# Two pairs of token tiles in attention, and which tile of the first pair goes first

## The chip, the cores and the metric

The kernel runs on all eight cores of one Trainium2 chip. Each core computes 256 tokens of the output (half of one of four batches) and exchanges nothing with the others, so a core repeats what it needs of the other half of its batch. The metric is the device time of the slowest core, in microseconds (us). On each core TensorE (PE) multiplies and transposes, VectorE (DVE) and ScalarE (ACT) do elementwise work and reductions, GpSimd (POOL) does some small steps, and SyncE (SP) issues DMAs. Matmul results lie in PSUM, eight banks of 128 x 512 floats.

## The reference, cut to what matters

A decoder of two layers, each of three sublayers with a residual and a layer norm. The change lies in the first sublayer, causal attention with rotary positions over 512 tokens, 16 heads of 32 features:

```python
x = _layernorm(x + _L0_attn_ref(x, L0_attn_Wqkv, L0_attn_Wout), axis=-1)
...
q = q * cos + rotate_half(q) * sin
k = k * cos + rotate_half(k) * sin
scores = jnp.einsum('bhqd,bhkd->bhqk', q, k) * scale
scores = jnp.where(causal[None, None], -jnp.inf, scores)
attn = jax.nn.softmax(scores, axis=-1)
out = jnp.einsum('bhqk,bhkd->bhqd', attn, v)
return out @ Wout.T
```

Behind it come a mixing sublayer, a feed-forward network with 4-bit weights (unpacked by DVE while attention runs), linear attention, a state-space scan with a gate, and a second feed-forward network.

## The kernel before, in words

The 512 tokens are four tiles of 128. For each tile PE makes q, k and v. `turn_heads(tt)` transposes q and k of tile `tt` (32 transposes, L396, into PSUM banks 4 to 7); ACT and DVE copy the results out (L587, L693). Tile 3 is turned late, inside the attention loop at step 2.

Attention proper works in *units* of one token tile and one pair of heads: 4 tiles by 8 pairs, 32 units. A unit of tile 2 or 3 is *long* (384 or 512 columns of scores, each head in a bank of its own: 0 and 1), a unit of tile 0 or 1 is *short* (both heads share bank 2). The list `UNIT` takes the first two tiles of `TILES` in turns over the eight pairs, then the other two. A unit `u` passes through a pipeline, and every engine's program is written step by step, in this order within a step on PE:

1. scores of unit `step` (L442) and the causal mask (L447);
2. weighted values of unit `step - 4` (L478): 12 matmuls for tile 2, 8 for tile 1;
3. where a tile ended three steps ago, `spread_inverses` (L489): 16 small matmuls that spread 1/sum over the rows, into bank 5 for the first and third tile of `TILES`, into bank 2 for the second and fourth;
4. where a tile ended seven steps ago, its output projection (L109 to L111);
5. transposes of the probabilities of unit `step - 2` (L458): 6 for tile 2 (banks 3 and 4), 4 for tile 1 (bank 5).

A short unit's second head is scored after item 2. DVE takes the row maxima (L731 for a long unit, twice; L736 for a short one, once) and, in each step, does a third of the unpacking of a weight piece (L870, L874, L877), sometimes a copy of transposed probabilities (L741) and a part of the output weight (L774). ACT takes the exponentials (L618), copies transposed probabilities (L627 for long, L631 for short) and the spread inverses (L646), in the order exponentials, inverses, probabilities.

Ahead of a tile's first unit PE waits for the turned heads of all tiles up to it: `wait_turned` puts eight waits for each such tile on PE's queue, so 16 for tile 1, 24 for tile 2, 32 for tile 3, 8 for tile 0. Each is an instruction of its own, whether or not it is long satisfied.

`first_plan` gives each use of a bank its number in the order of the steps; a writer waits until the use ahead of it was read. When a tile is done, it is normalized, and the next sublayer's transposes take the tiles in the order of `TILES`.

Of the kernel before, what the change touches and what calls it, by code (L numbers as in the profile page):

```python
# [162 lines left out]
def turn_tokens(k, pe, plan, name, layer, tiles):  # L163

    def turn(f, tile):
        return k.nc.tensor.transpose(plan.psum((name, f))[:, tile * P:(tile + 1) * P],
                                     k.x[:, tile, f * P:(f + 1) * P], k.ident[:])

    last = len(tiles) - 1
    for f in range(NE):  # L170
        plan.wait_free(pe, (name, f))
        for i in range(last):
            if f == 0:
                wait_normed(k, pe, layer, i)
            turn(f, tiles[i])
    wait_normed(k, pe, layer, last)
    for f in range(NE):
        plan.filled(turn(f, tiles[last]), (name, f))
# [5 lines left out]
STACK = P // HD  # L184
GROUPS = H // STACK
PAIRS = H // 2
TILES = [1, 2, 3, 0]
UNIT = [(tile, pair) for two in (TILES[:2], TILES[2:]) for pair in range(PAIRS) for tile in two]
UNITS = len(UNIT)

# [10 lines left out]
def ended(u):  # L201

    if 0 <= u < UNITS and UNIT[u][1] == PAIRS - 1:
        return UNIT[u][0], TILES.index(UNIT[u][0])
    return None
# [759 lines left out]
def scan_loads(k, sp):  # L965
    d = k.d

    for j in range(2):
        k.r_plan.wait_full(sp, ("S", UNIT.index((TILES[-1], 2)), j))
    sp.dma_start(k.s_w_in[:], d["s_w_in"]).then_inc(k.s_w_in_in, 16)  # L970
# [5 lines left out]
def scan_input(k, pe, t):  # L976
    plan = k.s_plan
    if t == 0:
        pe.wait_ge(k.s_w_in_in, 16)
        pe.wait_ge(k.s_ctx_in, 16)  # L980
    plan.wait_free(pe, ("in", t))
    for c in range(CT):
        done = k.nc.tensor.matmul(plan.psum(("in", t)), k.s_w_in[:, c, t * P:(t + 1) * P], k.s_ctx[:, c, :],
                                  start=c == 0, stop=c == CT - 1)
    plan.filled(done, ("in", t))
# [34 lines left out]
def scan_tensor(k, pe):  # L1020
# [30 lines left out]
    def mixing_product(lt):  # L1051
        plan.wait_free(pe, ("ym", lt))
        for i in range(NE):
            if lt == 0:
                plan.wait_released(pe, ("xT1", i))
                k.r_plan.wait_released(pe, ("aT", i))
            done = nc.tensor.matmul(plan.psum(("ym", lt)), k.m_xT[:, i, lt * P:(lt + 1) * P], k.m_aT[:, i, :],  # L1057
                                    start=i == 0, stop=i == NE - 1)
        plan.filled(done, ("ym", lt))
# [19 lines left out]
    for t in range(1, NE):  # L1079
        scan_input(k, pe, t)  # L1080
    turn_tokens(k, pe, plan, "xT1", 0, TILES)
    mixing_product(0)
# [1058 lines left out]
```

## Time and profile before

| what | value |
|---|---|
| median of 3 runs (lowest, highest) | 500.69 us (499.87, 503.94) |
| profiled execution, its own time | 499.95 us |
| span of its slowest core | 498.1 us |
| attention loop on PE, first scores to last weighted values | about 70 to 160 us |
| cores' spans | 489.5 to 498.2 us |

A line of a timeline has the start, the duration and the engine, then the source line, the operation, output <- input, shape and count. What stands in square brackets is the idle time of the engine just before it and what ended it. "issue" means that the engine waited for nothing that the profile shows. Matmuls are pipelined, so that the starts of successive rows tell more than their durations, which overlap.

### The profile page before, as it was taken

The page shows a single profiled execution, that of the slowest core. Times are in us where ns is not written, and L with a number is a line of the kernel's source. Part 1 is how long each engine was busy: PE and PEld are TensorE (multiplying, and loading weights), DVE is VectorE, ACT ScalarE, POOL GpSimd, SP SyncE. Part 2 cuts the span into 40 slices and gives each one's busy share as a digit, 9 for nine tenths or more (in the row PEclk, how much of TensorE's full clock was granted, in tenths as well). Part 3 has the DMA queues.
Part 4 walks back from the last instruction along what each step waited for, and adds up shares of the span by engine and source line. Part 5 has one row for each costly group of instructions (what it writes and reads, how often), then busy time and mean ns, then how long its engine had stood idle before and what let it go on. Part 6 is the DMA issues. An engine that isn't in the chain of part 4 may idle for free.

```text
span 498.1 us, 7344 instructions; the slowest of 8 cores (489.5 to 498.2 us)
## 1 busy us (share of the span) xinstructions
PE 451.6 (91%) x2202; PEld 301.6 (61%) x2202; DVE 360.5 (72%) x541; ACT 253.4 (51%) x441; POOL 144.0 (29%) x120
## 2 busy tenths in 40 slices
PE   3999979979898899699999999987999958999995
PEld 2767858757676543344444444435777437999994
DVE  1836737986597797889999999988975574354343
ACT  3534556976375357667867985512224233333510
POOL 0143420001210212523645664677610141000001
PEclk9999998999999998799999999997888878888887
DMA  7700054653349025000005300000270006433301
GB/s 215 217 2 1 1 150 140 145 143 78 74 107 242 10 64 128 0 0 0 2 0 145 131 1 0 3 0 0 86 248 6 0 1 222 158 127 130 126 0 42
DMA packets 11669, 39.13 MB, mean 79 GB/s; under 512 B 2016, under 2 KB 2400, under 8 KB 10352
## 3 DMA queue, kind: packets, MB, share of 16 engines
q1 hardware_dynamic: 11632, 38.67, 26.1%
q8 instruction: 19, 0.31, 0.3%
q14 instruction: 18, 0.15, 0.1%
HBM read 38.14 MB, written 0.52 MB: 78 GB/s over the span
## 4 chain that ended last, share of the span: by engine, by line
PE 68%; DVE 16%; issue 9%; ACT 3%; POOL 2%; DMA 1%; DVEq 0%; POOLq 0%; SPq 0%; ACTq 0%
PE psum L1028 15%; PE psum L109 9%; PE psum L111 9%; PE psum L110 9%; DVE s_state L1205 4%; PE psum L1494 3%; PE psum L1057 3%; PE psum L396 3%; PE psum L478 2%; PE psum L458 2%; DVE s_decay L1187 2%; PE psum L442 2%; DVE x L149 1%; ACT r_p L618 1%; DVE s_state L1194 1%
## 5 line engine op out<-in xcount | busy, mean ns | idle before, releaser
L1028 PE MATMUL psum<-f_xT,f_w 128*128 128x512 f32 x176 | 81.2, 616 | 2.2 <-ACT f_xT L1149 2.2
L1028 PEld LDWEIGHTS psum<-f_xT,f_w 128*128 128x128 f32 x176 | 33.6, 196 | 43.4 <-issue 43.4
L138 POOL TENSOR_TENSOR var_eps<-mean_var,ln_eps 128x1 f32<-128x1 f32 x20 | 8.4, 418 | 156.9 <-DVE mean_var L131 156.9
L1348 POOL TENSOR_TENSOR s_decay<-s_decay,s_u 128x1024 f32<-128x1024 f32 x16 | 34.9, 2182 | 46.1 <-DVE s_state L1205 30.3
L1167 ACT ACTIVATE s_decay<-s_dt,s_a 128x512 f32<-128x512 f32 x64 | 40.8, 712 | 9.0 <-DVE s_state L1205 8.8
L618 ACT ACTIVATE r_p<-psum,r_neg_max 128x256 f32<-128x256 f32 (+3 forms) x64 | 33.5, 534 | 21.5 <-DVE r_neg_max L736 12.5
L109 PE MATMUL psum<-w_xl,w_hi 128*128 128x256 f32 x128 | 39.5, 308 | 1.1 <-DVE w_xl L1900 1.1
L1205 DVE TENSOR_TENSOR_SCAN s_state<-s_decay,s_state 128x1028 f32<-128x1028 f32 x16 | 39.6, 2473 | 0.7
L1042 PE MATMUL psum<-f_down,f_hT 128*128 128x512 f32 x88 | 39.3, 598 | 0.0
L110 PE MATMUL psum<-w_xh,w_lo 128*128 128x256 f32 x128 | 38.9, 304 | 0.0
L111 PE MATMUL psum<-w_xh,w_hi 128*128 128x256 f32 x128 | 38.9, 304 | 0.0
L1850 ACT CAST w_hi<-w_raw 128x3072 fp32r<-128x3072 f32 x8 | 22.1, 2759 | 31.7 <-PE psum L111 30.4
L1356 POOL TENSOR_TENSOR s_y<-s_y,s_state 128x1024 f32<-128x1024 f32 x16 | 36.7, 2294 | 4.8 <-DVE s_state L1215 3.8
L109 PEld LDWEIGHTS psum<-w_xl,w_hi 128*128 128x128 f32 x128 | 28.2, 220 | 2.7 <-issue 2.4
L442 PE MATMUL psum<-r_ks,r_qs 128*128 128x256 f32 (+3 forms) x64 | 22.1, 384 | 8.4 <-ACT r_pT L627 2.5
L110 PEld LDWEIGHTS psum<-w_xh,w_lo 128*128 128x128 f32 x128 | 28.2, 220 | 0.6 <-issue 0.3
L1042 PEld LDWEIGHTS psum<-f_down,f_hT 128*128 128x128 f32 x88 | 16.3, 190 | 19.9 <-issue 19.9
L111 PEld LDWEIGHTS psum<-w_xh,w_hi 128*128 128x128 f32 x128 | 28.2, 220 | 0.0
L811 POOL TENSOR_TENSOR r_al<-r_att,r_ah 128x512 fp32r<-128x512 f32 x4 | 5.2, 1290 | 76.4 <-ACT r_ah L652 76.4
L1912 DVE TENSOR_TENSOR w_hl<-w_h,w_hh 128x512 fp32r<-128x512 f32 x8 | 5.5, 693 | 29.0 <-ACT w_hh L1893 29.0
L458 PE MATMUL psum<-ident,r_p 128*128 128x128 f32 x160 | 24.2, 283 | 1.9 <-DVE summed L760 1.0
L478 PE MATMUL psum<-r_pT,r_v 128*32 128x128 f32 x320 | 24.6, 284 | 1.2 <-ACT r_pT L627 0.7
(208 smaller groups left out, 1088.8 us busy)
## 6 DMA issues: line engine op xcount, KB each, us to landing
w_raw<-in_w_chunks SPq DMA_DIRECT2D x8, 1536.0 KB, 7.2
f_words<-in_f_words SPq DMA_DIRECT2D x17, 512.0 KB, 5.1
f_scales<-in_f_scales SPq DMA_DIRECT2D x17, 256.0 KB, 5.3
r_raw<-in_wqkv SPq DMA_DIRECT2D x3, 1024.0 KB, 11.1
l_raw<-in_l_w SPq DMA_DIRECT2D x4, 768.0 KB, 10.2
x<-in_x SPq DMA_DIRECT2D x4, 256.0 KB, 5.4
r_raw_o<-in_wout SPq DMA_DIRECT2D x1, 1024.0 KB, 11.0
l_wo<-in_l_wo SPq DMA_DIRECT2D x1, 1024.0 KB, 4.8
```

Of the source, the lines that this page charges most:

```text
L109: nc.tensor.matmul(out, w_hi, x_lo, start=start, stop=False)
L110: nc.tensor.matmul(out, w_lo, x_hi, start=False, stop=False)
L111: return nc.tensor.matmul(out, w_hi, x_hi, start=False, stop=stop)
L458: done = nc.tensor.transpose(out[:, kt * P:(kt + 1) * P], k.r_p[:, u % 3, j, kt * P:(kt + 1) * P], k.ident[:])
L478: done = nc.tensor.matmul(plan.psum(("PV", u))[row:row + HD, f * P:(f + 1) * P], k.r_v[:, kt, head * HD:(head + 1) * HD], k.r_pT[:, u % 2, ...
L618: plan.released(nc.scalar.activation(k.r_p[:, u % 3, j, 0:cols], head_place(k, plan, "S", u, j), ACT.Exp, bias=k.r_neg_max[:, u % 2, j:j + 1],
L1028: done = nc.tensor.matmul(plan.psum((what, t)), k.f_w[:, col:col + P], k.f_xT[:, c, :], start=c == 0, stop=c == NE - 1)
L1042: done = nc.tensor.matmul(plan.psum(("y", tt)), k.f_hT[:, t, tt * P:(tt + 1) * P], k.f_down[:, col:col + E], start=t == 0, stop=t == FT - 1)
L1167: done = nc.scalar.activation(k.s_decay[:, n % DECAYS, :, t, 1:], k.s_dt[:, t, :].rearrange("p (h l) -> p h l", h=2), ACT.Exp, scale=k.s_a ...
L1205: k.nc.vector.tensor_tensor_scan(flat, k.s_decay[:, n % DECAYS, 1].rearrange("p t l -> p (t l)"), flat, 0.0, ALU.mult, ALU.add).then_inc(k ...
L1348: k.nc.gpsimd.tensor_tensor(before, before, k.s_u[:, :, 0:BEFORE], ALU.mult).then_inc(k.s_weighed_ok, 1)
L1356: k.nc.gpsimd.tensor_tensor(k.s_y[:], k.s_y[:], k.s_state[:, n % STATES, :, 1:], ALU.add).then_inc(k.s_added_ok, 1)
```

## The change

`TILES` holds the order of the tiles. Its first two entries trade places; nothing else is edited.

```diff
 PAIRS = H // 2
-TILES = [1, 2, 3, 0]
+TILES = [2, 1, 3, 0]
 UNIT = [(tile, pair) for two in (TILES[:2], TILES[2:]) for pair in range(PAIRS) for tile in two]
```

Of the first sixteen steps the even ones are now long and the odd ones short. Tile 2 becomes the first tile to end (unit 14) and tile 1 the second (unit 15). PE has as many instructions as before, of the same kinds.

First place: PE's program from the first scores of the loop to the first transpose of tile 3 (`r_ks`, `r_qs` are the turned keys and queries, 384 columns long, 256 short). Before:

```order
L442 MATMUL psum<-r_ks,r_qs 128x256 [waits consts_made,bank_free4,bank_free5,bank_free6,bank_free7,bank_free2]
L447 MATMUL psum<-mask_b,ident_b 128x128
L442 MATMUL psum<-r_ks,r_qs 128x256 [waits bank_full2]
L447 MATMUL psum<-mask_b,ident_b 128x128
L442 MATMUL psum<-r_ks,r_qs 128x384 [waits bank_free4,bank_free5,bank_free6,bank_free7,bank_free0]
L442 MATMUL psum<-r_ks,r_qs 128x384 [waits bank_free1]
L447 MATMUL psum<-mask_b,ident_b 128x128 x2
L396 MATMUL psum<-ident,r_stack 128x128 [waits r_q_lo_ok,bank_free4]
```

Now:

```order
L442 MATMUL psum<-r_ks,r_qs 128x384 [waits consts_made,bank_free4,bank_free5,bank_free6,bank_free7,bank_free0]
L442 MATMUL psum<-r_ks,r_qs 128x384 [waits bank_free1]
L447 MATMUL psum<-mask_b,ident_b 128x128 x2
L442 MATMUL psum<-r_ks,r_qs 128x256 [waits bank_free4,bank_free5,bank_free6,bank_free7,bank_free2]
L447 MATMUL psum<-mask_b,ident_b 128x128
L442 MATMUL psum<-r_ks,r_qs 128x256 [waits bank_full2]
L447 MATMUL psum<-mask_b,ident_b 128x128
L396 MATMUL psum<-ident,r_stack 128x128 [waits r_q_lo_ok,bank_free4]
```

The long unit and its 24 waits for turned heads come first, the short one and its 16 second. A name stands once in brackets however many waits carry it.

Second place: PE at step 17, where the first tile's inverses are spread (L489) and unit 15 is transposed (L458, from `r_p`), and the scores of step 18 follow. Before:

```order
L489 MATMUL psum<-ident,r_inv_sum 32x128 [waits r_inv_sum_ok,bank_free5]
L489 MATMUL psum<-ident,r_inv_sum 32x128 x15
L458 MATMUL psum<-ident,r_p 128x128 [waits bank_free0,bank_free3]
L458 MATMUL psum<-ident,r_p 128x128 x2
L458 MATMUL psum<-ident,r_p 128x128 [waits bank_free1,bank_free4]
L458 MATMUL psum<-ident,r_p 128x128 x2
L442 MATMUL psum<-r_ks,r_qs 128x512 [waits bank_free0]
```

Now:

```order
L489 MATMUL psum<-ident,r_inv_sum 32x128 [waits r_inv_sum_ok,bank_free5]
L489 MATMUL psum<-ident,r_inv_sum 32x128 x15
L458 MATMUL psum<-ident,r_p 128x128 [waits bank_free2,bank_free5]
L458 MATMUL psum<-ident,r_p 128x128
L458 MATMUL psum<-ident,r_p 128x128 [waits bank_free2]
L458 MATMUL psum<-ident,r_p 128x128
L442 MATMUL psum<-r_ks,r_qs 128x512 [waits bank_free0]
```

The inverses and the transposes right behind them now both write bank 5; before, the transposes wrote banks 3 and 4.

Third place: ACT at steps 16 to 18 (`summed` holds the copied inverses, `r_pT` transposed probabilities). Before:

```order
L618 ACTIVATE r_p,r_row_sum<-psum,r_neg_max 128x512 [waits r_neg_max_ok] x2
L631 COPY r_pT<-psum 128x2x256 [waits bank_full5]
L618 ACTIVATE r_p,r_row_sum<-psum,r_neg_max 128x128 [waits r_neg_max_ok]
L618 ACTIVATE r_p,r_row_sum<-psum,r_neg_max 128x128
L646 COPY summed<-psum 128x512 [waits bank_full5,norm_done0]
L627 COPY r_pT<-psum 128x384 [waits bank_full3]
L627 COPY r_pT<-psum 128x384 [waits bank_full4]
```

Now:

```order
L618 ACTIVATE r_p,r_row_sum<-psum,r_neg_max 128x512 [waits r_neg_max_ok] x2
L627 COPY r_pT<-psum 128x384 [waits bank_full3]
L627 COPY r_pT<-psum 128x384 [waits bank_full4]
L618 ACTIVATE r_p,r_row_sum<-psum,r_neg_max 128x128 [waits r_neg_max_ok]
L618 ACTIVATE r_p,r_row_sum<-psum,r_neg_max 128x128
L646 COPY summed<-psum 128x512 [waits bank_full5,norm_done0]
L631 COPY r_pT<-psum 128x2x256 [waits bank_full5]
```

The copy of the inverses (L646) still stands behind the exponentials of unit 17; the copies of a long and of a short unit around it have traded places.

## Rows read from the trace of the kernel before

**Rows 1.** The profile page's head.

```profile
span 498.1 us, 7344 instructions; the slowest of 8 cores (489.5 to 498.2 us)
```

**Rows 2.** Timeline of PE, core 0, 64 to 80 us: start, duration, instruction [idle before].

```profile
64.88 4.01 PE L396 MATMUL psum<-ident,r_stack 128*128 128x128 f32 x32
...
70.00 0.35 PE L442 MATMUL psum<-r_ks,r_qs 128*128 128x256 f32 x1 [1.11 <-DVE r_ks L693]
...
70.78 0.23 PE L447 MATMUL psum<-mask_b,ident_b 128*128 128x128 bf16 x1
73.31 0.98 PE L442 MATMUL psum<-r_ks,r_qs 128*128 128x384 f32 x2 [2.30 <-issue]
...
74.32 6.02 PE L396 MATMUL psum<-ident,r_stack 128*128 128x128 f32 x32
```

**Rows 3.** Windows, core 0: length; PE, PEld, DVE, ACT, POOL busy (count); granted clock; DMA share, GB/s.

```profile
74.00:76.00 2.00, 2.00 (x11) 1.92 (x11) 1.48 (x3) 0.82 (x3) 0.00 (x0) 0.50 0.94 212
...
95.00:100.00 5.00, 4.90 (x50) 3.63 (x50) 5.00 (x9) 5.00 (x17) 0.00 (x0) 1.00 0.30 93
...
110.00:115.00 5.00, 5.00 (x63) 3.72 (x62) 2.92 (x6) 2.31 (x8) 0.00 (x0) 0.67 0.61 161
...
155.00:160.00 5.00, 4.10 (x91) 3.32 (x91) 2.70 (x4) 1.86 (x5) 0.00 (x0) 1.00 0.96 222
```

**Rows 4.** Timeline of PE, core 0, steps 12 to 15.

```profile
99.18 0.63 PE L478 MATMUL psum<-r_pT,r_v 128*32 128x128 f32 x8
...
100.39 0.60 PE L442 MATMUL psum<-r_ks,r_qs 128*128 128x384 f32 x2
...
102.56 0.35 PE L442 MATMUL psum<-r_ks,r_qs 128*128 128x256 f32 x1
...
104.26 0.59 PE L442 MATMUL psum<-r_ks,r_qs 128*128 128x384 f32 x2
```

**Rows 5.** Timeline of DVE, core 0: the row maxima of unit 13.

```profile
102.35 1.01 DVE L731 TENSOR_REDUCE r_neg_max<-psum 128x1 f32<-128x384 f32 x2
```

**Rows 6.** Timeline of ACT, core 0: first and last instruction of a short unit's exponentials.

```profile
101.40 0.47 ACT L618 ACTIVATE r_p<-psum,r_neg_max 128x256 f32<-128x256 f32 x1 [0.34 <-DVE r_neg_max L736]
...
102.22 0.20 ACT L618 ACTIVATION_READ_ACCUMULATOR r_p<-psum,r_neg_max 128x1 f32 x1
```

**Rows 7.** Timeline of PE, core 0, steps 16 to 19.

```profile
109.28 0.70 PE L442 MATMUL psum<-r_ks,r_qs 128*128 128x512 f32 x2 [2.50 <-ACT r_pT L627]
...
113.77 0.23 PE L447 MATMUL psum<-mask_b,ident_b 128*128 128x128 bf16 x1
...
114.94 0.88 PE L458 MATMUL psum<-ident,r_p 128*128 128x128 f32 x6
115.57 0.71 PE L442 MATMUL psum<-r_ks,r_qs 128*128 128x512 f32 x2
...
119.31 0.30 PE L442 MATMUL psum<-r_ks,r_qs 128*128 128x128 f32 x1 [0.45 <-ACT summed L646]
...
119.61 0.85 PE L478 MATMUL psum<-r_pT,r_v 128*32 128x128 f32 x12
```

**Rows 8.** Timeline of ACT, core 0, step 17.

```profile
114.62 0.37 ACT L618 ACTIVATE r_p<-psum,r_neg_max 128x128 f32<-128x128 f32 x1 [1.69 <-DVE r_neg_max L736]
...
115.32 0.58 ACT L646 COPY summed<-psum 128x512 f32<-128x512 f32 x1
```

**Rows 9.** Timeline of PE, core 0, step 33 (third tile's inverses, unit 31).

```profile
157.49 0.43 PE L458 MATMUL psum<-ident,r_p 128*128 128x128 f32 x2 [0.89 <-ACT summed L646]
```

**Rows 10.** Timeline of PE, core 6: scores of steps 16 and 18.

```profile
107.64 0.70 PE L442 MATMUL psum<-r_ks,r_qs 128*128 128x512 f32 x2 [2.50 <-ACT r_pT L627]
...
113.00 0.71 PE L442 MATMUL psum<-r_ks,r_qs 128*128 128x512 f32 x2
```

**Rows 11.** Timelines of PE, cores 0 and 6: the same matmul of the third tile's projection.

```profile
164.93 0.39 PE L109 MATMUL psum<-r_wo_lo,r_ah 128*128 128x512 f32 x1
...
162.13 0.39 PE L109 MATMUL psum<-r_wo_lo,r_ah 128*128 128x512 f32 x1
```

## The prediction

> **What bounds the kernel now.** I read the page's head first, then the chain of waits through attention, then the timelines of PE, ACT and DVE there, and the clock by windows. The slowest core spans 498.1 us [rows 1]; its execution took 499.95 us, 0.74 below the median of 500.69. The change can only act between the end of the first transposes (about 69 us) and the start of the second half of attention. Behind that, programs are equal but for which tile is handled first, at equal cost: output projection, residual and norm have the same shapes for every tile.
>
> Three stretches have to be seen. First, the start. PE sits still for 1.11 us, does the short unit 0, sits still for 2.30 us, and does the long unit 1 [rows 2]. The second gap is put down to "issue": no engine holds PE. What stands there in its program is 24 waits for turned heads and one for a bank. From the last mask to the next scores it is 73.31 - 70.78 = 2.53 us, so about 0.10 us for each wait. Behind that gap the clock is at half, 1.2 GHz [rows 3], and the 32 transposes that follow take 6.02 us where the same 32 took 4.01 at full speed [rows 2]. Second, steps 2 to 15. Here DVE and ACT are busy without a pause (5.00 of 5 us from 95 to 100 [rows 3]; ACT with overlapping instructions), and PE runs close behind: the scores of unit 15 start at 104.26, 0.9 us after the maxima of unit 13 ended (102.35 + 1.01) [rows 4, 5]. Third, the passage to the second half: 2.50 us of idle PE in front of unit 16, where its 32 waits stand, again low clock (0.67 on average from 110 to 115), and then PE as the bound: DVE is busy for 2.92 of those 5 us, and ACT idles 1.69 us before unit 17's exponentials [rows 3, 7, 8].
>
> **The change part by part.** Total work of each engine is unchanged. DVE's list for steps 2 to 13 has the same members in another order (six long and six short maxima, three copies, the same unpacking and weight parts), so a DVE that is never idle ends the maxima of unit 13 at the same time as before. What moves the time is what stands at the seams.
>
> *a. The start.* Before unit 0 now stand 26 waits instead of 18, before unit 1 17 instead of 25. At 0.10 us each the first gap grows by 0.8 us and the second shrinks by 0.8: nothing in the sum. The long pair now falls before the second gap, where the clock was still full, and takes some 0.7 us instead of the 1.2 that it took from 73.31 to the mask's end [rows 2]; the short pair behind the gap may take 0.3 more than its 1.0 at half clock. So the transposes of tile 3 start 0.2 us earlier (bounds: 0.5 earlier if the short pair keeps its duration, 0 if it loses what the long one gains). **-0.2.** What hides nothing here: all later work waits for these transposes.
>
> The Trainium skill, page Advanced Engine Details and Errata, section Miscellaneous Facts, gives 50 to 100 ns for a sequencer's reading of a semaphore. The row's 0.10 us lies at the upper end; at 50 ns the gaps would trade 0.4 us instead of 0.8, and the sum of the two stays the same, so by the page the term would still be -0.2 (an estimate).
>
> *b. The last step of the first half.* Before, step 15 was long, now it is short, and a step before it long. A long step lasts 2.17 us (100.39 to 102.56), a short one 1.70 (102.56 to 104.26) [rows 4]: PE passes step 15 0.47 us faster. Against this, unit 15 now shares bank 2 with the short unit 13 and needs both of its exponentials done: 1.02 us from the first one's start to the last readout's end [rows 6]. From 103.36 [rows 5] plus 0.1 that gives 104.48, and 0.14 more to PE (unit 14 started at 102.56, the readout ended at 102.42), 104.6 against 104.26. **-0.47 + 0.35 = -0.1**; bounds -0.5 (no delay) and +0.35 (no saving). The 32 waits before unit 16 are the same, and so is their gap: the exponentials of unit 15, whose end it hid before, are covered now too.
>
> *c. Steps 16 and 17.* Four more value matmuls in step 16, four fewer in 17: zero. Two more transposes in step 16, at the half clock. The 32 transposes of tile 3 took 6.02 us at it, 0.19 each [rows 2], so two cost 0.38; at full speed 0.2. **+0.4.**
>
> *d. The new wait.* The inverses of the first tile and the transposes of unit 15 both go to bank 5 now. The transposes have to wait until ACT has copied the inverses (L646), and ACT does that only after the exponentials of unit 17, which wait for DVE's maxima, which wait for the mask. Before: mask from 113.77 to 114.00; exponentials from 114.62; copy from 115.32 to 115.90 [rows 7, 8]. So the copy ends 1.90 us after the mask, and PE sees it 0.1 to 0.15 later; the transposes stood 0.94 us behind the mask (114.94). **+1.1.** The nearest row is the same meeting in the second half, where unit 31 is short: PE idles 0.89 us for the same copy [rows 9], although no exponentials stand ahead of it. That is the lower bound among slow cores; without any wait the term is 0. Behind the waiting transposes on PE's queue are the scores of step 18, and for these DVE and ACT have nothing else that matters: the delay is passed on. Unit 15 has four transposes now, not six: 0.63 us from 114.94 to 115.57, so **-0.2** for two. Nothing else used bank 5 in between: the wait of the inverses for unit 14's copy disappears, since unit 14 is long now.
>
> *e. Steps 18 and 19.* Four more value matmuls in step 18 cost 0.22 (0.85 against 0.63 [rows 4, 7]), but PE waits 0.45 us at step 19 for ACT's copy of the second inverses [rows 7], which hides them. Four fewer in step 19: **-0.2**, and they stand ahead of the second head's scores, on the path.
>
> Sum: -0.2 - 0.1 + 0.4 + 1.1 - 0.2 - 0.2 = **+0.8 us** on core 0. It stays to the end: core 6 is 2.57 us ahead of core 0 at step 18 (113.00 against 115.57) and 2.80 ahead at the third tile's projection [rows 7, 10, 11]. On cores that keep the full clock at step 16 the terms are smaller (c 0.2 instead of 0.4), about +0.5; core 6 shows what the fall costs: 5.36 us from step 16 to 18 against 6.29 [rows 7, 10]. The slowest cores are those that had the fall, so +0.8 counts, less a little if the order of the cores changes. From the profiled 499.95 this gives 500.75; from the median of 500.69, 501.5, where the highest of three runs (503.94) says that the median may itself lie high by half a microsecond. I take **501.0**.
>
> **The rivals.**
> - *The clock holds at the start* (faster). The idle time before the transposes is 1.9 + 1.5 us instead of 1.1 + 2.3. If it does not fall, the 32 transposes take 4.01 instead of 6.02 us [rows 2], -2.0, and the time is 499.0; if it also holds at step 16, 0.9 less, 498.1. For: the longest gap is shorter. Against: the idle sum is equal and ends at nearly the same time. 0.15.
> - *Nothing is left of the new wait* (no change). PE loses 1.1 us at step 17, but if DVE is late there with its unpacking, the work behind waits for DVE anyway. For: DVE was full in the first half [rows 3]. Against: DVE and ACT both idle at these steps [rows 3, 8]. Without d, the sum is -0.2: 500.5. 0.18.
> - *One more fall of the clock* (slower). The new idle microsecond at step 17 comes 5 us after the gap of 2.5, while the clock is just back. If PE drops again, steps 17 to 19 run at half speed: the fall at step 16 cost 6.29 - 5.36 = 0.9, the one at the start 2.0, so +0.9 to +2.0 on top, 502.0 to 503.0. It decides only if the wait is 1 us or more right behind a low stretch. Against: with 0.89 us of idle at step 33, the clock is full from 155 to 160 [rows 3, 9]. 0.12.
> - *The change does nothing to the order that matters*: the instruction order shows both traded places, so 0.02.
>
> **How the numbers follow.** Forecast 0.53: 501.0. The range leaves out the low half of the first rival's double case and takes the slow one whole, with the bounds of a to e (-0.5, -0.4, -0.2, -1.1 below, +0.2, +0.45, +0.1 above): 498.3 to 503.3. A measurement of this kernel can tell about 1% from no change, 5 us. No rival reaches that by itself; only several clock falls more or fewer per run could, as core 6 (at 489.5 the shortest of the spans in [rows 1]) shows can happen. Faster by over 1% 0.03, within 1% 0.94, slower by over 1% 0.03.
>
> **What the changed profile would show.** Gaps of about 1.9 and 1.5 us in front of the first two units, and the clock at half when tile 3 is turned (step a and the first rival). Unit 16's scores within 0.5 us of 109.0 on core 0 (b). A wait of 0.9 to 1.2 us in front of the transposes of step 17, ended by ACT's L646, and the scores of step 18 between 116 and 116.9 (d). The projection's matmul at 165.3 to 166 (e and the sum). If the wait at step 17 is there and the time behind it is not, the second rival is right; if there is no wait, step d is wrong. A start of step 16 that is earlier by more than a microsecond would say that DVE was not the bound of the first half.

## The result, and where the trace shows the loss

The changed kernel takes 505.69 us (median of 12 runs, 503.42 to 546.79) against 500.62 for the kernel before (12 runs, 498.44 to 503.94). The medians are 1.0% apart; in some executions, of any kernel, the cores of one die read a lower clock and run longer, and with those left out the ratio is 1.0083, with a 95% interval of 1.0049 to 1.0117. So the change made the kernel slower by 0.8%. That is within the 1% bound, but the time is above the forecast of 501.0 and its range, which ended at 503.3. The profiled execution took 506.61 us. Its page head and its cores:

```profile
span 504.8 us, 7344 instructions; the slowest of 8 cores (485.2 to 504.8 us)
```

```profile
core 0: 503.6 us, clock 0.903
core 1: 499.4 us, clock 0.913
...
core 4: 485.2 us, clock 0.962
...
core 6: 504.8 us, clock 0.904
```

The slowest core is now core 6, and the span grew by 6.7 us against [rows 1]. First the start, PE on core 6 (start, duration, instruction, idle before it and what ended it), which answers to [rows 2]:

```profile
71.25 0.59 PE L442 MATMUL psum<-r_ks,r_qs 128*128 128x384 f32 x2 [1.96 <-DVE r_ks L693]
...
73.26 0.55 PE L442 MATMUL psum<-r_ks,r_qs 128*128 128x256 f32 x1 [1.29 <-issue]
...
74.57 6.22 PE L396 MATMUL psum<-ident,r_stack 128*128 128x128 f32 x32
```

The gaps are 1.96 and 1.29 us where they were 1.11 and 2.30, and the transposes of tile 3 still run at half clock. Then the passage to the second half on the same core, which answers to [rows 4, 7]:

```profile
105.39 0.36 PE L442 MATMUL psum<-r_ks,r_qs 128*128 128x256 f32 x1
...
106.61 0.61 PE L458 MATMUL psum<-ident,r_p 128*128 128x128 f32 x4
110.00 0.74 PE L442 MATMUL psum<-r_ks,r_qs 128*128 128x512 f32 x2 [2.79 <-ACT r_pT L631]
...
112.34 1.54 PE L458 MATMUL psum<-ident,r_p 128*128 128x128 f32 x6
...
114.92 1.08 PE L489 MATMUL psum<-ident,r_inv_sum 128*32 128x128 f32 x32
117.04 0.63 PE L458 MATMUL psum<-ident,r_p 128*128 128x128 f32 x4 [1.04 <-ACT summed L646]
117.42 0.71 PE L442 MATMUL psum<-r_ks,r_qs 128*128 128x512 f32 x2
...
121.17 0.30 PE L442 MATMUL psum<-r_ks,r_qs 128*128 128x128 f32 x1 [0.23 <-ACT summed L646]
```

The wait for bank 5 is there: 1.04 to 1.05 us, ended by the copy of the inverses, on all eight cores. ACT's row, which answers to [rows 8]:

```profile
115.61 0.37 ACT L618 ACTIVATE r_p<-psum,r_neg_max 128x128 f32<-128x128 f32 x1 [1.16 <-DVE r_neg_max L736]
...
116.31 0.58 ACT L646 COPY summed<-psum 128x512 f32<-128x512 f32 x1
```

The copy ends at 116.89 and the transposes start 0.15 later. Cores start at slightly different times, so I compare stretches between landmarks of PE, in us. The third tile's projection is its first L109, and L1028 is the first matmul of the feed-forward network.

| stretch | before, core 0 | before, cores 5 to 7 | after, cores 0, 4, 6, 7 | after, cores 1, 2, 3, 5 |
|---|---|---|---|---|
| turning of tile 2 to unit 16 | 44.4 | 43.1 | 44.6 to 44.7 | 43.1 to 43.2 |
| unit 16 to unit 18 | 6.3 | 5.4 | 7.4 | 8.5 |
| unit 18 to first projection | 9.2 | 9.2 | 9.0 | 9.0 |
| first to third projection | 38.0 | 37.8 | 37.8 to 37.9 | 37.8 to 38.3 |
| third projection to first L1028 | 44.2 | 44.2 | 45.8 to 45.9 (core 4: 44.1) | 44.1 to 44.2 |

Up to the third projection the slow cores lose 1.1 us (0.2 + 1.1 - 0.2): near the forecast of 0.8. Four cores of after (1, 2, 3, 5) took another 1.1 us from unit 16 to 18; the part on the rivals comes back to them. Behind the third projection, where both programs are equal but for the tile handled first, core 6 of after loses another 1.6 against core 0 of before, and later 3.5 more. Here is how the 1.6 looks. PE in the mixing sublayer: before, core 0, then after, core 6:

```profile
191.19 3.70 PE L1076 MATMUL psum<-s_dt_low,s_w_dt 16*128 16x512 f32 x8
194.82 5.40 PE L1057 MATMUL psum<-m_aT,m_xT 128*128 128x512 f32 x8
```

```profile
192.71 4.12 PE L1076 MATMUL psum<-s_dt_low,s_w_dt 16*128 16x512 f32 x8
196.76 6.62 PE L1057 MATMUL psum<-m_aT,m_xT 128*128 128x512 f32 x8
```

Eight equal matmuls take 5.40 us in one and 6.62 in the other. The windows (columns as in [rows 3]) show the clock there, again before and after:

```profile
195.00:196.00 1.00, 1.00 (x2) 0.45 (x3) 0.89 (x2) 0.91 (x2) 0.86 (x2) 0.60 1.22 215
...
198.00:200.00 2.00, 2.00 (x5) 0.72 (x3) 1.01 (x1) 2.00 (x2) 0.00 (x0) 0.85 0.00 0
```

```profile
198.00:200.00 2.00, 2.00 (x3) 0.79 (x3) 0.82 (x2) 1.91 (x2) 0.22 (x1) 0.50 0.03 10
200.00:202.00 2.00, 2.00 (x3) 0.67 (x2) 0.95 (x1) 2.00 (x2) 0.00 (x0) 0.50 0.00 0
```

PE is busy throughout (2.00 of 2 us), but the granted clock is at its half level (1.2 GHz) from 195.2 to 198.6 before, and from 196 to past 202 after. It also falls near the gaps between 403 and 417 us. Before, core 0:

```profile
403.00:405.00 2.00, 1.44 (x6) 1.21 (x7) 1.72 (x4) 0.96 (x3) 0.38 (x1) 0.56 0.00 0
405.00:407.00 2.00, 2.00 (x8) 1.39 (x8) 1.93 (x3) 2.00 (x1) 0.94 (x1) 0.53 0.04 8
407.00:409.00 2.00, 1.85 (x9) 0.85 (x7) 0.88 (x2) 0.24 (x1) 2.00 (x1) 0.81 0.00 0
```

After, core 6:

```profile
413.00:415.00 2.00, 0.69 (x1) 0.00 (x0) 1.06 (x3) 0.00 (x0) 0.61 (x3) 0.61 0.00 0
415.00:417.00 2.00, 0.81 (x5) 0.59 (x6) 1.36 (x2) 0.00 (x0) 1.86 (x3) 0.81 0.00 0
417.00:419.00 2.00, 2.00 (x6) 0.68 (x6) 0.85 (x2) 1.07 (x2) 1.17 (x1) 0.61 0.00 0
419.00:421.00 2.00, 1.41 (x7) 1.24 (x6) 2.00 (x2) 0.00 (x0) 0.00 (x0) 0.50 0.77 172
421.00:423.00 2.00, 2.00 (x11) 2.00 (x11) 1.70 (x1) 0.00 (x0) 0.00 (x0) 0.50 0.96 319
```

On core 0 of before the clock fell in this region once, from 403 to 407, and read 0.81 from 407 on. Here it falls from 407 to 414 and a second time from 418 to 424, in front of and inside the last sublayer's matmuls. This region and what follows cost core 6 of after 3.0 us more than core 0 of before; the other 0.5 are lost at a fall near 210 us.

Late in the kernel a core's clock, where it is not at half, reads 1.00 on some cores and 0.81 on others. In the profiled executions of before and after the 0.81 begins at 348 to 354 us on most of the cores that get it and near 412 to 416 on the rest; in those of the calls e, b and f it begins at 315 us at the earliest. In call c it also comes and goes in stretches far earlier in the kernel. The low cores of a kernel span 9 to 15 us more than its high ones. How many cores of an execution get the 0.81 decides its time more than most edits below, so I set beside each median the median spans of single cores, sorted by their mean clock: above 0.95 ("high"), and 0.87 to 0.93 ("low"). Cores between the two, and the few below 0.87 in executions of 520 us and more, are in neither group; in call c four in ten lie between. All five kernels of a call (the letter of a label) ran on one chip, and the four calls on four chips; which chip the first comparison ran on is not known.

By these groups the changed kernel in the first comparison had 486.4 on high cores and 501.7 on low ones.

### The profile page after: what moved, and what is told of

Read it like the earlier page. It is cut to its first block, busy times and chain, and to the rows that moved or that the text cites. A ratio compares the mean times of both kernels' runs of the same rounds, so it can differ in the third digit from the quotient of the medians.

```text
span 504.8 us, 7344 instructions; the slowest of 8 cores (485.2 to 504.8 us)
## 1 busy us (share of the span) xinstructions
PE 457.0 (91%) x2202; PEld 304.8 (60%) x2202; DVE 360.8 (71%) x541; ACT 254.2 (50%) x441; POOL 143.6 (28%) x120
## 4 chain that ended last, share of the span: by engine, by line
PE 67%; DVE 16%; issue 8%; ACT 3%; POOL 2%; DMA 2%; DVEq 0%; SPq 0%; POOLq 0%; ACTq 0%
PE psum L1028 15%; PE psum L109 9%; PE psum L110 9%; PE psum L111 9%; DVE s_state L1205 3%; PE psum L1057 3%; PE psum L1494 3%; PE psum L396 3%; PE psum L478 2%; PE psum L458 2%; DMA r_raw<-in_wqkv 2%; DVE s_decay L1187 2%; PE psum L442 2%; DVE x L149 1%; ACT r_p L618 1%
## 5 line engine op out<-in xcount | busy, mean ns | idle before, releaser
L1028 PE MATMUL psum<-f_xT,f_w 128*128 128x512 f32 x176 | 81.5, 618 | 2.2 <-ACT f_xT L1149 2.2
L1028 PEld LDWEIGHTS psum<-f_xT,f_w 128*128 128x128 f32 x176 | 33.6, 196 | 43.4 <-issue 43.4
L618 ACT ACTIVATE r_p<-psum,r_neg_max 128x384 f32<-128x384 f32 (+3 forms) x64 | 33.4, 530 | 20.8 <-DVE r_neg_max L736 10.5
L109 PE MATMUL psum<-w_xl,w_hi 128*128 128x256 f32 x128 | 40.4, 315 | 0.6 <-DVE w_xl L1900 0.6
L1205 DVE TENSOR_TENSOR_SCAN s_state<-s_decay,s_state 128x1028 f32<-128x1028 f32 x16 | 39.5, 2468 | 0.7
L109 PEld LDWEIGHTS psum<-w_xl,w_hi 128*128 128x128 f32 x128 | 29.1, 227 | 2.6 <-issue 2.4
L442 PE MATMUL psum<-r_ks,r_qs 128*128 128x384 f32 (+3 forms) x64 | 23.0, 390 | 8.0 <-ACT r_pT L631 2.8
L458 PE MATMUL psum<-ident,r_p 128*128 128x128 f32 x160 | 24.4, 284 | 3.0 <-ACT summed L646 1.9
```

The source lines that it names most:

```text
L109: nc.tensor.matmul(out, w_hi, x_lo, start=start, stop=False)
L458: done = nc.tensor.transpose(out[:, kt * P:(kt + 1) * P], k.r_p[:, u % 3, j, kt * P:(kt + 1) * P], k.ident[:])
L618: plan.released(nc.scalar.activation(k.r_p[:, u % 3, j, 0:cols], head_place(k, plan, "S", u, j), ACT.Exp, bias=k.r_neg_max[:, u % 2, j:j + 1],
L1028: done = nc.tensor.matmul(plan.psum((what, t)), k.f_w[:, col:col + P], k.f_xT[:, c, :], start=c == 0, stop=c == NE - 1)
L1205: k.nc.vector.tensor_tensor_scan(flat, k.s_decay[:, n % DECAYS, 1].rearrange("p t l -> p (t l)"), flat, 0.0, ALU.mult, ALU.add).then_inc(k ...
```

## The experiments

The theory after the result: **D**, the wait for bank 5 is the cause, it delays the rest by 1.1 to 1.4 us, and the low stretches of the clock behind attention grow or shrink with the time at which they are met. The rival **O**: the order costs by itself.

| kernel | median, us (before in its call) | high cores (before) | low cores (before) |
|---|---|---|---|
| e1, old order, 20 waits at step 17 | 491.43 (499.54) | 486.9 (484.9) | 499.9 (497.5) |
| e2, new order, bank 3 | 499.19 (499.54) | 485.1 (484.9) | 497.1 (497.5) |
| e3, old order, few waits | 483.95 (499.54) | 479.2 (484.9) | 493.1 (497.5) |
| e4, new order, few waits | 494.24 (499.54) | 479.4 (484.9) | 492.4 (497.5) |
| b1, changed kernel | 501.59 (498.88) | 487.6 (484.9) | 499.8 (497.6) |
| b2, changed, 20 waits at step 20 | 494.30 (498.88) | 485.0 (484.9) | 499.7 (497.6) |
| b3, old order, 20 waits at step 20 | 502.50 (498.88) | 486.4 (484.9) | 499.9 (497.6) |
| b4, new order, few waits, bank 3 | 493.45 (498.88) | 477.5 (484.9) | 492.4 (497.6) |
| c1, changed, time steps spread | 505.01 (500.01) | 488.5 (486.6) | 500.8 (496.9) |
| c2, old order, time steps spread | 501.02 (500.01) | 487.2 (486.6) | 497.6 (496.9) |
| c3, b4 with time steps spread | 495.65 (500.01) | 482.4 (486.6) | 495.9 (496.9) |
| c4, e3 with time steps spread | 494.60 (500.01) | 482.7 (486.6) | 491.9 (496.9) |
| f1, changed kernel | 502.03 (499.13) | 487.0 (484.1) | 499.7 (497.1) |
| f2, as e2 | 499.50 (499.13) | 485.1 (484.1) | 497.5 (497.1) |
| f3, old order, 14 waits at step 17 | 501.74 (499.13) | 486.8 (484.1) | 499.6 (497.1) |
| f4, as b2 | 499.87 (499.13) | 484.9 (484.1) | 499.8 (497.1) |

**e1: an idle time at step 17 in the old order.** The waits are satisfied since the start of the kernel.

```diff
+        if step == 17:
+            for _ in range(20):
+                pe.wait_ge(k.consts_made, CONSTS)
```

> The kernel before, with 20 satisfied waits on PE at step 17, so that PE idles there for about a microsecond (0.7 to 1.3) with the old order of tiles. Theory P (phase): the new wait costs its own microsecond, and by shifting everything behind it by that much it changes at which idle places of TensorE, at 200 us and behind, the granted clock falls and for how long; then the time goes up by clearly more than the idle, +3 to +6 us, and the slowest cores show more low stretches behind 190 us than in the kernel before (7 us instead of 3.5 at 195, one more near 416). Rival L (local): a microsecond is a microsecond; +1 us, low stretches as before, and the change's other 4 us come from the order itself (the start of attention, banks, DVE's steps).

PE idles 1.6 us there, and high cores end 2.0 us later, low ones 2.4. That is more than the idle time itself, so L missed, and less than the 3 to 6 us that P forecast, so P missed its range too. The ratio of like executions is 1.0029 (1.0013 to 1.0045). The raw median, 491.43, misleads: five of its nine executions had no low core, against six of before's twenty.

**e2: the new order without the wait.** The first tile's inverses go to bank 3.

```diff
-            order.append((("inv", tile), 2 if place % 2 else 5))
+            order.append((("inv", tile), 2 if place % 2 else 5 if place else 3))
```

> The changed kernel, with the first tile's spread inverses in bank 3 instead of bank 5, so that the transposes of unit 15 no longer wait for their copy. Both theories: the 1.04 us of idle in front of the transposes of step 17 goes, and the scores of step 18 start about 1 us earlier against those of step 16. Theory P: the program behind stands about where it stood in the kernel before, and so does the clock: 500 to 502 us. Rival L (the order itself costs the rest): -1 from 505.7, 504 to 505 us.

There is no wait at step 17, and unit 16 to 18 takes 6.2 to 6.3 us again on seven cores (7.4 on core 3, with a longer low stretch). Both groups have the spans of before within 0.4 us. This speaks for D and against O.

**e3 and e4: few waits.** A tile's first unit waits for at most four releases instead of for 8 to 32.

```diff
-            for tt in range(UNIT[step][0] + 1):
-                wait_turned(tt)
+            for g in range(GROUPS if UNIT[step][0] else 0):
+                plan.wait_released(pe, ("turn", UNIT[step][0], 1, g))
```

> The kernel before, with one wait for each of the four banks ahead of a tile's first unit instead of eight for every tile up to it (4 instead of 16, 24 and 32, and none for tile 0). If each wait costs 0.10 us of PE's queue, the 2.30 us of idle in front of unit 1 shrinks to 0.3 or less, the 2.50 in front of unit 16 to under 1 (then bound by the exponentials of unit 15, about 1.1 behind), the clock does not fall at 72 or 110 us, and the scores of step 18 start 4 to 7 us earlier. Theory P: the total moves by these 4 to 7 us plus or minus up to 5 for the clock behind; rival L: by 4 to 7 us, 494 to 497. If the gaps are no issue of waits, nothing changes.

> The changed kernel with the same few waits as the run before it in this call. Rival L: its distance to that run is that of the two kernels with all waits, +5 us; theory P: the local distance is the wait at step 17, about 1 us, and the rest of the distance is whatever the clock does, between -4 and +6 us.

The ratios to before are 0.9888 (0.9869 to 0.9908) and 0.9886 (0.9820 to 0.9952). The start of e3, core 0:

```profile
64.95 4.01 PE L396 MATMUL psum<-ident,r_stack 128*128 128x128 f32 x32
...
70.17 0.59 PE L442 MATMUL psum<-r_ks,r_qs 128*128 128x384 f32 x2 [0.44 <-DVE r_ks L693]
71.73 5.47 PE L396 MATMUL psum<-ident,r_stack 128*128 128x128 f32 x32 [0.84 <-DVE r_stack L724]
```

The 2.30 us of "issue" in front of unit 1 have become 0.44 us of waiting for DVE, and tile 3 is turned 6.8 us after tile 2 instead of 9.4. So these gaps were the waits themselves, about 0.10 us each, as the prediction had read them. The clock held at 110 us, as expected, but not at 72: the 32 transposes take 5.47 us, not 4.01.

In e4 the wait for bank 5 is longer than in the changed kernel. PE, core 0:

```profile
108.63 0.63 PE L458 MATMUL psum<-ident,r_p 128*128 128x128 f32 x4 [1.59 <-ACT summed L646]
```

Unit 16 to 18 takes 6.4 us, where e3 has 5.7. Yet e4 ends where e3 does (high 479.4 against 479.2, low 492.4 against 493.1), since from the turning of tile 2 to unit 16 it takes 38.0 to 38.4 us and e3 39.2 to 39.5. So with few waits the new order is about 1.2 us faster up to unit 16, and the wait for bank 5 takes 0.7 of it back. L's forecast of 5 us of distance missed; P's, with 4 to 6 us either way, decides nothing here.

**b1 and f1: the changed kernel again, on two chips.**

> The changed kernel itself, beside the kernel before and the three others of this call. Behind step 18 it stands where the kernel before with an idle of 1.6 us at step 17 stood (projection of the first tile at 125.3 to 126.4 us in both), and that kernel was 1 to 2 us over the kernel before. Theory P (what the clock does behind depends on the starting time of the rest alone): the changed kernel is 1 to 3 us over the kernel before here as well, and the +5 of its first measurement was a matter of how many of its cores met the longer low stretches. Rival: it is again +4 to +6 over the kernel before; then something other than the time at which the rest starts carries the rest of the difference.

> The changed kernel once more, beside the next three on one chip. Theory D (the wait on bank 5 at step 17 is the whole cause; its 1.0 us delays the rest by 1.1 to 1.3 us, and low stretches of the clock behind attention turn that into 2 to 5 us on the slowest core): 2 to 5 us over the kernel before, spans of cores with the full late clock about 487, against 485. Rival O (the order costs by itself, through the start and step 16): this kernel, the one with bank 3 and the kernel before with an idle microsecond don't sort by that microsecond.

It is 2.7 and 2.9 us over before, not 5.1. The first comparison's excess lies on its low cores alone: 501.7 there, 499.8 and 499.7 here, while its high cores (486.4) are no slower than these (487.6 and 487.0). In ten of its twelve executions the slowest core ended at 503.7 us or later, f1's low cores end at 501.1 at most. In the profiled executions the difference lies late: from the first matmul of linear attention (346 us) to the end core 6 of after takes 158.7 us, f1's two low cores 155.5 and 155.7. They too have two low stretches between 403 and 425 us, but each is half as long as those of after. That the other executions of the first comparison had the long ones too is likely but not shown, since only one was profiled.

**b2, f4 and b3: a delay behind the wait.** As e1, with `step == 20`, in the new order (b2, f4) and the old one (b3).

> The changed kernel with 20 satisfied waits on PE at step 20, an idle of 0.8 to 1.6 us. If each microsecond counts once: +0.8 to +1.6 on the changed kernel. Theory P: any value between -3 and +4, with the low stretches behind 190 us at other places or of other length than in the changed kernel.

> The changed kernel with 20 satisfied waits at step 20, which start everything behind the first projection 1 us later than in the changed kernel. Theory H (how much a delay becomes in the end depends on the hour at which the rest starts, and goes up and down with it): the cores with the full late clock end at 485, 1.5 to 2.5 us before those of the changed kernel although they start the rest later. Rival S (a delay only adds): they end at 488 to 489, 1 us or more after those of the changed kernel.

> The kernel before with the same 20 waits at step 20. If each microsecond counts once: +0.8 to +1.6 on the kernel before. Theory P: like the kernel before with an idle at step 17 (1 to 2 us over), since the rest of the program starts at nearly the same time.

From unit 18 to the first projection each takes 0.8 to 1.1 us more. In the old order, high cores end 1.5 us later and low ones 2.3. In the new one they end 2.6 us (b2 against b1) and 2.1 us (f4 against f1) **earlier**, on two chips. PE in f4, core 0:

```profile
192.05 3.70 PE L1079 MATMUL psum<-s_dt_low,s_w_dt 16*128 16x512 f32 x8
195.67 3.70 PE L1060 MATMUL psum<-m_aT,m_xT 128*128 128x512 f32 x8
200.72 1.55 PE L166 MATMUL psum<-ident,x 128*128 128x128 f32 x12 [1.34 <-DVE summed L1243]
```

The eight matmuls that took 5.40 and 6.62 us above take 3.70: the clock holds, and the stretch from third projection to first L1028 is 42.7 us. Six of f4's cores have 42.7, two 45.8; of f1's, four have 44.2, four 45.8. The medians of low cores don't show this gain (499.7 and 499.8). Why is open: the two low cores of f4's profile had the 42.7 us too, and ended at 497.9 and 497.2. So the same work, met at another time, costs 0, 1.5 or 3 us more.

**b4: new order, few waits, bank 3.**

> The new order with 4 waits ahead of a tile's first unit and the first inverses in bank 3. Without any effect of the clock: the idle in front of unit 15's transposes (about 1 us) goes, so 1 us below the same kernel with bank 5 (494.2 on cores with the lower granted clock late in the kernel, 481.5 to 483 without), and below both kernels of the case by 1 to 2%.

The ratio is 0.9846 (0.9775 to 0.9917), the lowest of all, though its interval overlaps those of e3 and e4; high cores are 7.4 us under before. The wait has not vanished here but moved. PE, core 0:

```profile
107.05 1.08 PE L489 MATMUL psum<-ident,r_inv_sum 128*32 128x128 f32 x32 [1.04 <-ACT r_pT L627]
108.06 0.66 PE L458 MATMUL psum<-ident,r_p 128*128 128x128 f32 x4
```

The inverses now wait 1.04 us for ACT to copy unit 14 out of bank 3, and unit 16 to 18 takes 5.9 us, 0.5 less than in e4. High cores are 1.9 us under e4, low ones the same. Against e3, whose before had the same 484.9 in its call, b4 gains 1.7 on high cores and 0.7 on low ones (five and eight cores).

**c1 to c4: is it the narrow matmuls?** At 191 us eight matmuls use only 16 rows of the array (L1076), and the clock falls behind them though PE never idles. In c1 to c4 they are spread out.

```diff
-    mixing_product(2)
-    time_steps()
-    mixing_product(3)
+    mixing_product(2, (0, 1))
+    time_step(0)
+    mixing_product(2, (2,))
+    time_step(1)
...
+    mixing_product(3, (0,))
+    time_step(3)
+    mixing_product(3, (1, 2, 3))
```

> The changed kernel, with the four matmuls of the time steps (L1076, 16 rows of the array each) no longer in one block behind the third mixing product but one at a time between pieces of four or eight matmuls of the mixing products (L1057). Same matmuls, same sums. Theory N (the eight narrow matmuls in a row make the clock fall at 195 us, and how long it stays low depends on when the rest starts): no low stretch between 188 and 203 us on any core, and from the third tile's projection to the first matmul of the feed-forward network 42.6 us on every core, where the changed kernel had 44.1 to 45.8; time 1.5 to 3 us below the changed kernel (spans of cores with the full clock late about 485, against 487). Rival T (the fall has another cause, and only lies there by its hour): a low stretch of 3 to 7 us remains between 190 and 205 us and the segment keeps 44 us or more. Rival A (the fourth time step comes 1 us later and ACT's chain behind it is the bound): the clock holds, but the segment keeps 43.5 us or more with an idle PE behind.

> The kernel before with the same edit of the time steps. Theory N: no low stretch at 188 to 203 us, segment 42.6 instead of 44.2 us; 0.5 to 2 us below the kernel before; against the changed kernel with this edit it is ahead by the local shift alone, 1.1 to 1.4 us on cores of the same late clock, instead of 2 to 5. Rival T: low stretch of 3.5 us stays. If the difference between this kernel and the changed one with the edit stays at 2 us or more on cores of equal late clock, the stretch at 195 us was not where the shift grew, and the later ones (at 340 and 405 us) are.

> The changed order with 4 or 0 waits ahead of a tile's first unit instead of 8 to 32, the first tile's inverses in bank 3, and the time steps spread out. Theory N: 1.5 to 2.5 us below the same kernel with the time steps in a block (spans 477.5 at full late clock, 492.2 at the lower one), so about 476 and 490.5; time 0.975 to 0.985 of the kernel before. Rival T: 477.5 and 492.2 again.

> The order of before with the few waits and the time steps spread out. Theory N: 1.5 to 2.5 us below the same kernel with the block (479.4 and 493.7), so about 477.5 and 492; between this and the changed order with bank 3 stay 1 to 2 us in either state of the late clock. Rival T: 479.4 and 493.7 again.

Theory N fell as a remedy. Against b4 and e3, with the 1.7 us between their befores taken off, c3 lost 3.2 us and c4 1.8 on high cores. c1's high cores are 1.9 us over before, 0.8 to 1.0 nearer than b1's and f1's, but its low ones are 3.9 over, 1.3 to 1.7 farther. The clock did not fall to half between 191 and 197 us on 21 of the 32 profiled cores, but no core came to 42.6 us; the best took 44.7. PE in c2, core 0:

```profile
195.98 2.84 PE L1058 MATMUL psum<-m_aT,m_xT 128*128 128x512 f32 x6
201.03 3.81 PE L166 MATMUL psum<-ident,x 128*128 128x128 f32 x16 [2.20 <-DVE summed L1248]
```

The products end 1.4 us sooner than in before (0.8 of it because this core was that much ahead at the third projection), but the next wait grew from 1.12 to 2.20 us, and the fall came behind it: the transposes take 3.81 us at half clock. That is rival A with rival T. On six cores of the 32 it got worse than that. In c1, core 4, the clock was at half from 194.7 us to 208.4, through the last two pairs of spread narrow matmuls and the full ones behind them, and the stretch took 51.7 us:

```profile
197.43 2.07 PE L1078 MATMUL psum<-s_dt_low,s_w_dt 16*128 16x512 f32 x2
199.43 2.08 PE L1058 MATMUL psum<-m_aT,m_xT 128*128 128x512 f32 x2
201.44 2.07 PE L1078 MATMUL psum<-s_dt_low,s_w_dt 16*128 16x512 f32 x2
```

Two matmuls take 2.07 us here, 1.12 in c2. The spreading is not the only difference there. On all six of these cores the clock read 0.81 just ahead of the fall (here from about 186 us, before any narrow matmul), which no profiled execution of another call shows so early. Of the 26 others, 12 had such a reading between 183 and 194 us and no stretch of that length; the 14 without it took 44.7 to 47.0 us. So call c does not separate the spreading from the 0.81, and its comparisons with b4 and e3 are the weaker for it. Between c1 and c2, in one call, the wait's price is 1.3 us on high cores, 3.2 on low ones and 4.0 in the median.

**f2 and f3: the same microsecond, taken out and put in, on the chip of f1.**

> The changed order with the first tile's inverses in bank 3, so that nothing waits at step 17. Theory D: within 0.5 us of the kernel before, and 2 to 4 us below the changed kernel in this call. Rival O: it stays with the changed kernel, within 1 us.

> The order of before with 14 satisfied waits ahead of the probabilities' transposes of step 17, which by the 20 waits that gave 1.6 us of idle are worth 1.0 us, as long as the change's wait. Theory D: cores of the full late clock 1.5 to 2.5 us over the kernel before, as in the changed kernel, and the median 1.5 to 4 us over before. Rival O: at most 1.0 us over before, and the changed kernel clearly above this one.

PE at step 17 in f2, core 0, and in f3, core 1:

```profile
115.05 1.08 PE L489 MATMUL psum<-ident,r_inv_sum 128*32 128x128 f32 x32
116.06 0.66 PE L458 MATMUL psum<-ident,r_p 128*128 128x128 f32 x4
```

```profile
115.44 0.85 PE L458 MATMUL psum<-ident,r_p 128*128 128x128 f32 x6 [0.88 <-issue]
```

The medians sort by that microsecond alone: with it 502.03 (new order) and 501.74 (old order), without it 499.50 (new) and 499.13 (old). The cores say the same, 487.0 and 486.8 against 485.1 and 484.1; 499.7 and 499.6 against 497.5 and 497.1. These are differences of medians of 10 to 96 cores, without an interval. D holds for the 2.7 and 2.9 us of b1 and f1: taking the wait out brings them back, and an idle time of its length in the old order makes them. The order by itself is at most 0.4 us in the median and on low cores, and 1.0 on high ones in this call, 0.2 in that of e2. That D's way also made the 5.1 us of the first comparison is not shown, as nothing but the two kernels ran there. One forecast was a little low: f3's high cores are 2.7 us over before, where D had 1.5 to 2.5.

## Why the prediction was wrong, by its own steps

- **a, the start**: right. The gaps were forecast at 1.9 and 1.5 us and came at 1.96 and 1.29, with the clock at half; tile 3 is turned 9.3 us after tile 2, before 9.4.
- **b, the last step of the first half**: sign wrong. It was put at -0.1 with bounds of -0.5 and +0.35; from the start of tile 3's transposes to unit 16 the slow cores took 0.3 to 0.5 us more than core 0 of before. With a it was to gain 0.3 us; unit 16 comes 0.2 later after the turning of tile 2 (44.6 against 44.4). The short step did save time (4.61 us from unit 15's scores to unit 16's, 5.02 before), but unit 15 came 0.88 us later after the start of tile 3's transposes, 0.2 of it from these (6.22 for 6.02), where 0.35 was put down. The two fewer transposes gained nothing at that place: from the first of them to unit 16 it is 3.39 us (106.61 to 110.00), as it was 3.38 before on core 0. Only the idle time grew, 2.79 for [rows 7]'s 2.50: the 32 waits in front of unit 16 seem to run beside the transposes and to set the length of this passage.
- **c, d and e**: right. c and d together were to give 1.3, the trace has 1.1; the wait was put at 1.1 and is 1.04. Step e's -0.2 is there, with 0.23 us of idle left of 0.45. On core 0 unit 18 starts at 116.3, in the range given, but this core was 0.6 us ahead at the turning of tile 2 already (64.29, before 64.88). In the Trainium skill's page Advanced Engine Details and Errata, section Miscellaneous Facts, reading a semaphore from a sequencer costs 50 to 100 ns. The rows of before (0.10 us for each wait) lie at its upper end. The six waits that e1 has more than f3 added 0.7 us of idle (1.6 and 0.88), 0.12 each, a little above it; that both show less idle in all than 20 or 14 times 0.10 us would be explained if the first waits run beside the matmuls ahead of them, which no run isolates.
- **"It stays to the end"**: this step failed, and it cost the forecast. The sum was +1.1 us at the third projection, as good as forecast, and +6.2 at the end of the slowest core's span, both counted from the turning of tile 2. The step let the sum pass 1 to 1 through 330 us, on the ground that a lead of 2.6 us at step 18 was still 2.8 at the third projection. That is 45 us of way, and holds (37.8 to 38.5 from the first projection to the third in every kernel). Behind it are stretches where PE stands near a fall of the clock: at 195, 205, 340, 403 and 414 us. There the same work took 42.7, 44.2 or 45.8 us, and the last one 3 us more or less. e1, f3 and b3 show that a delay of 0.9 to 1.6 us becomes 2.3 to 2.5 on the low cores in the *old* order too; b2 and f4 that one more microsecond can bring some back. In the first comparison the medians moved by 5.1.
- **The rivals**: the one on the slow side, one more fall, was right in part, and wrong on the place that mattered. It sought the fall at step 17. On cores 1, 2, 3 and 5 the low stretch did get longer in this passage (on core 1 it lasts from 107.6 us to 114.4, on core 6 from 110.5 to 113.9), and those cores took 8.5 us from unit 16 to 18, 1.1 more than the other four, where before 5.4 or 6.3 stood. They were not the slowest. The falls that cost the metric most were 90 and 300 us later. "Nothing is left of the wait" was wrong: all eight cores pass it on.
- **The range**: the text itself named "several clock falls more or fewer per run" as what could reach 5 us, and left it out of the sum. Nor do its ends come out of the bounds named: these give 498.8 and 501.75, and with the slow rival's 2.0 us 503.75, where 498.3 and 503.3 stand.

The Trainium skill, page TensorE: Matmul & The Clock Gate, section What's actually happening, says that the chip judges PE's activity by a clockwork that runs free of the program's start, so that one kernel has more or fewer slow matmuls from run to run. The stretches of 42.7, 44.2 and 45.8 us for equal instructions agree with that.

What stays open: why the low cores of the first comparison were 2 us slower than in b1 and f1, and what the clock at 195 us answers to. That it falls behind narrow matmuls with PE busy is seen; that they alone cause it is not shown: f4 holds its clock through the same eight matmuls, and spreading them moved the fall.

## What to carry to other kernels

A shift of one microsecond in a kernel with several short waits on PE need not stay one: list the places behind the change where the granted clock falls, look on all cores at how long each low stretch is, and let the range take in one stretch more and one less. When two uses of a PSUM bank become neighbours, give one another bank, and look whether the wait has only moved to the new one. Here it took out the loss but for 0.4 us in the median and 0.2 to 1.0 on high cores; in b4 a wait as long stood at the new bank. Waits that were satisfied long ago cost about 0.10 us each on PE's queue here, and dropping them took 4 to 6 us off like cores (e3).

## What the runs showed of the hardware

- The granted clock fell to its half level with PE busy without a pause, behind eight matmuls that use 16 rows of the array (195 us). Once (c1, core 4) it stayed there for 13.7 us with PE busy, partly among such matmuls and partly with full ones alone, after a reading of 0.81. It also held at 1.00 through the same eight (f4, core 0).
- 14 satisfied waits left 0.88 us of idle on PE (f3), 20 left 1.6 (e1).
- Adding about 1 us of waits to a program made its high cores 2.1 to 2.6 us faster, on two chips (b2, f4).
- Late in the kernel (from 315 us at the earliest in the calls e, b and f) the granted clock reads 1.00 on some cores and 0.81 on others in the same execution. The low cores of a kernel span 9 to 15 us more than the high ones, and a median over few runs follows their number: e1's median lies 8 us under before's, though its cores are 2 us slower like for like.
